# First FFN products in float32 from x itself, with mean and root applied behind them

## What was changed

- **x stays transposed.** `add_products` of the last two steps does not write Y any more. ScalarE copies Y (steps 0 to 5 and the D term) to `Yt`; TensorE makes `YT`, channels by tokens, in banks 6 and 3: the products of step 6 by plain float32 matmuls with the identity, the transpose of `Yt`, and the products of step 7 half by half (`turned`, `last_added`). VectorE multiplies with the gate `sz`, no longer transposed, and adds x, which is now loaded transposed, into `xpT`, half by half. `xpT` has a 129th column of ones.
- **Float32 products.** Gate and up of chunk 0 and gate of chunk 1 are made from `xpT` and the float32 weights in `wgu` (`whole_half`); the column of ones gives each unit's sum of weights. Behind them ScalarE copies these sums (`weight_sums`), and VectorE subtracts mean times sum (`centre`) and multiplies the gate with one over the root (`scale`); for up of chunk 0 the root is multiplied into the routing weights (`weTR`). Mean and root come as rows over the partitions from two transposes (`prow`, `row`).
- **Logits** come from `xpT` ahead of the statistics; the mean is subtracted by sums of the router's weights (`gsum`, two matmuls in the softplus stage), the root enters in the exponential's scale.
- **x transposed back** (`xp`) for statistics and residual; `xn`, `xhi` and `xlo` come later, for all other products.
- **Down.** Only chunk 0 has down in float32; chunk 1 is split like the others. `gate(c)`, `down(c - 3)`, `up(c)` is the order from chunk 3 on.
- **Orders.** ScalarE takes the second `full_decay` of half 1 ahead of `tail`, `hist_decay(s)` behind the own decays of its group, and the weight splits in another order; GpSimd makes both diagonals of step 7 behind `leave_first`; TensorE has `states(1)` ahead of `both_exponents(3)`. Twenty matmuls on zeros go (ten of `keep_pace`, ten of `keep_awake` with `FILL_NORM`).

The diff's core:

```diff
@@ TensorE @@
+            def whole_half(c, w, k, ready):
+                bank = ps[:, w * SUMS + c, :]
+                pe.wait_ge(xp_ready, k + 1)
+                for i in range(CM):
+                    ins = mm(bank[:, i * WIDE:(i + 1) * WIDE], wgu[:, c, w, k, i * P:(i + 1) * P], xpT[:, k, :],
+                             start=(k == i == 0), stop=(k == H - 1), skip_group_check=True)
...
+            whole_half(0, 0, 0, g_ready)
+            for k in range(H):
+                pe.wait_ge(xp_ready, k + 1)
+                ins = nc.tensor.transpose(xp[:, k * P:(k + 1) * P], xpT[:, k, 0:T], ident[:, :])
+            ins.then_inc(xpT_psum, 1)
...
+            whole_half(0, 0, 1, g_ready)
+            whole_half(0, 1, 0, up_ready)
+            pe.wait_ge(x_mean, 1)
+            pe.wait_ge(x_rstd, 1)
...
+            whole_half(0, 1, 1, up_ready)
             pe.wait_ge(xn_ready, 1)
...
+            whole_half(1, 0, 0, g_ready)
+            whole_half(1, 0, 1, g_ready)
...
+            def last_added(h):
+                pe.wait_ge(prod_done, STEPS + h)
+                for k in range(PAIR):
+                    ins = mm(YT(h), ident[:, :], X[:, LATE - PAIR + k, h, :], start=False, stop=True,
+                             skip_group_check=True)
+                ins.then_inc(YT_ready, 1)
@@ VectorE @@
+            for h in range(H):
+                dve.wait_ge(YT_ready, h + 1)
+                nc.vector.scalar_tensor_tensor(YT(h), YT(h), tg[:, 0:1], sz[:, h, :], ALU.mult, ALU.mult).then_inc(yz_ready, 1)
+                dve.wait_ge(yz_ready, h + 1)
+                nc.vector.tensor_tensor(xpT[:, h, 0:T], YT(h), xrs[:, h, :], ALU.add).then_inc(xp_ready, 1)
...
+            def centre(c, w):
+                dve.wait_ge(row_kept, 1)
+                dve.wait_ge(wsum_kept, 2 * c + w + 1)
+                for i in range(CM):
+                    block = blocks(c, w)[:, i, :]
+                    ins = nc.vector.scalar_tensor_tensor(block, row[:, 0, :], wsum[:, 2 * c + w, i:i + 1], block,
+                                                         ALU.mult, ALU.add)
@@ GpSimd @@
-            diagonal(7, 0)
             pool.wait_ge(duT_kept, 1)
             leave_first()
-            diagonal(7, 1)
+            diagonals(7)
@@ ScalarE @@
             full_decay(1, 0)
+            full_decay(1, 1)
             act.wait_ge(tail_psum, 1)
...
-            full_decay(1, 1)
             cut(1)
```

More of the change, by code:

```diff
@@ L615, in silu @@
+            nc.scalar.activation(xhi[:, 1, :], pxT(1), ACT.Copy).then_inc(xhi1_ready, 1)
+            weight_sums(0, 1)
+            nc.scalar.preload_act_table_set("silu_and_others")
+            weight_sums(1, 0)
             def silu(c):
                 act.wait_ge(g_ready, c + 1)
[L617 removed]
+                if c < 2:
+                    act.wait_ge(g_scaled, c + 1)
+                else:
                     act.wait_ge(h_done, c - 1)
[L619 removed]
+                nc.scalar.activation(sg[:, c % 2, :].rearrange("p (i t) -> p i t", i=CM), blocks(c, 0),
+                                     ACT.Silu).then_inc(silu_done, 1)
@@ new lines, in scale @@
+            def scale(c):
+                dve.wait_ge(centred, 2 * c + 1)
+                nc.vector.tensor_tensor(blocks(c, 0), blocks(c, 0), row[:, 1, :].unsqueeze(1).to_broadcast([P, CM, T]),
+                                        ALU.mult).then_inc(g_scaled, 1)
+            centre(0, 0)
+            for k, came in enumerate((xhi0_ready, xhi1_ready)):
+                dve.wait_ge(came, 1)
+                nc.vector.tensor_tensor(xlo[:, k, :], pxT(k), xhi[:, k, :], ALU.subtract).then_inc(xlo_ready, 1)
@@ L843, in _ @@
+            centre(0, 1)
+            hidden(0)
+            centre(1, 0)
+            scale(1)
+            routed_gate(1)
+            hidden(1)
+            for c in range(2, CHUNKS):
+                routed_gate(c)
+                hidden_low(c - 1)
+                hidden(c)
+            hidden_low(CHUNKS - 1)
             dve.wait_ge(down_done, CHUNKS)
@@ L886, in _ @@
                         ins.then_inc(v_ready, 1)
+                if k == 0:
+                    pe.wait_ge(later_in, 16)
+                    pe.wait_ge(minus_set, 1)
+                    for j in range(H):
+                        ins = mm(pgsum, minus_one[:, :].to_broadcast([P, P]), c2("gate", j * E, E), start=(j == 0),
+                                 stop=(j == H - 1))
+                    ins.then_inc(gsum_psum, 1)
             keep_awake(0, 1)
@@ L1043, in _ @@
                 nc.tensor.transpose(pxT(k), xn[:, k * P:(k + 1) * P], ident[:, :]).then_inc(xnT_psum, 1)
-            def logits():
-                pe.wait_ge(xnT_kept, H)
-                for k in range(H):
-                    ins = mm(LG, xnT[:, k, :], c2("gate", k * E, E), start=(k == 0), stop=(k == H - 1))
-                ins.then_inc(lg_ready, 1)
+            whole_half(1, 0, 0, g_ready)
+            whole_half(1, 0, 1, g_ready)
             def gate(c):
@@ L1077, in product_of @@
                                start=(k == 0 and a == 0 and i == 0), stop=False, skip_group_check=True)
-                if c == 0 and w == 0:
-                    logits()
-                for k in reversed(range(H)):
-                    pe.wait_ge(xlo_ready, 2 - k)
+                for k in range(H):
+                    pe.wait_ge(xlo_ready, k + 1)
                     for units in blocks:
-                        ins = mm(bank[:, units], part[:, 0, w, k, units], xlo[:, k, :], start=False, stop=(k == 0),
+                        ins = mm(bank[:, units], part[:, 0, w, k, units], xlo[:, k, :], start=False, stop=(k == H - 1),
                                  skip_group_check=True)
```

342 lines of the change are left out of this document (192 added, 150 removed).

## The computation

```python
x = x + tanh(g_xattn) * ssm(ctx, layernorm(x))       # y = scan(...) + D*u, times silu(z), z = layernorm(x)

def ffn(x):                                          # x is layernorm(x) of the sum above, 256 wide
    router_logits = x @ gate_w.T                     # 32 experts
    masked_w = softmax over the 8 largest, 0 else
    g = einsum('th,eih->tei', x, w_gate_proj)        # 32 x 96 units
    u = einsum('th,eih->tei', x, w_up_proj)
    h = silu(g) * u * masked_w
    return einsum('tei,ehi->th', h, w_down_proj)

x = x + tanh(g_ffn) * ffn(layernorm(x))
```

## Baseline

| | us |
|---|---|
| median of 3 runs | 72.04 (72.03 to 72.08) |
| the profiled execution, whole time | 72.08 |
| its span on the slowest core (69.5 to 70.3 over the cores) | 70.3 |
| scan stage, last part (21.0 to 38.2): TensorE, VectorE, ScalarE, GpSimd busy | 17.12, 15.81, 16.42, 16.13 |
| between the stages (38.2 to 41.9) | 2.95, 2.32, 3.33, 3.70 |
| FFN stage (41.9 to 67.4) | 25.48, 13.77, 15.89, 23.36 |

### One profiled run, no edit

The page is one execution under the profiler, slowest core; times in us unless marked ns, Lnnn a source line. Parts: engine busy times, 40 slices in busy tenths (PEclk is TensorE's granted clock), DMA queues, the critical chain, the costliest instruction groups (busy, mean ns, idle before and its releaser), DMA issues.

```text
span 70.2 us, 1694 instructions; the slowest of 8 cores (69.5 to 70.3 us)
## 1 busy us (share of the span) xinstructions
PE 64.3 (92%) x605; PEld 53.3 (76%) x607; DVE 46.2 (66%) x90; ACT 51.5 (73%) x112; POOL 58.3 (83%) x67
## 2 busy tenths in 40 slices
PE   4999889869999999999999969999999999999930
PEld 1368458546898999999895229999899999999820
DVE  4118993897969999999996565539553538264720
ACT  3367489888999699999999987995084956574200
POOL 2039995789999999999679999999999999999200
PEclk9999999999999999999999999999999999999999
DMA  0989999999989999999820000000000000000002
GB/s 2 217 142 243 279 343 294 350 340 329 299 305 393 335 361 336 301 319 348 327 104 0 0 0 0 0 9 0 0 0 0 9 0 0 0 0 9 0 0 75
DMA packets 2584, 10.65 MB, mean 152 GB/s; under 512 B 520, under 2 KB 1032, under 8 KB 2320
## 3 DMA queue, kind: packets, MB, share of 16 engines
q1 hardware_dynamic: 2432, 10.52, 47.1%
q10 hardware_dynamic: 144, 0.02, 0.2%
HBM read 10.41 MB, written 0.13 MB: 150 GB/s over the span
## 4 chain that ended last, share of the span: by engine, by line
PE 55%; ACT 29%; DVE 8%; issue 4%; POOL 0%; ACTq 0%; DVEq 0%; POOLq 0%
PE ps L1076 15%; ACT dA L519 8%; PE ps L1110 8%; PE ps L1083 8%; PE ps L855 6%; PE ps L951 4%; PE ps L1100 4%; ACT early L536 3%; PE ps L966 3%; ACT ET L513 2%; DVE ch L664 2%; DVE ch L668 2%; ACT ET L530 2%; ACT early L530 2%; ACT L451 2%
## 5 line engine op out<-in xcount | busy, mean ns | idle before, releaser
L328 POOL TENSOR_TENSOR diagA<-ident,Aneg 128x256 f32<-128x256 f32 x14 | 8.2, 612 | 3.6 <-DVE Aneg L656 3.6
L825 DVE TENSOR_TENSOR softplus<-softplus,ps 128x384 f32<-128x384 f32 x8 | 4.4, 552 | 8.8 <-ACT softplus L619 7.1
L855 PE MATMUL ps<-zeros 128*128 128x512 bf16 x24 | 8.4, 464 | 1.1 <-POOL zeros L309 0.9
L519 ACT ACTIVATE dA<-dt,Aneg 128x127 f32<-128x127 f32 x28 | 8.9, 395 | 0.0
L744 DVE TENSOR_TENSOR_SCAN X<-dA,ps 128x512 f32<-128x512 f32 x7 | 8.5, 1216 | 0.5 <-PE ps L966 0.5
L619 ACT ACTIVATE softplus<-ps 128x384 f32<-128x384 f32 x8 | 3.8, 491 | 6.6 <-PE ps L1083 6.5
L370 POOL TENSOR_TENSOR ET<-ET,duT 128x512 f32<-128x512 f32 x6 | 7.6, 1275 | 0.1
L387 POOL TENSOR_TENSOR early<-wgu,early 128x384 f16<-128x384 f32 x8 | 7.2, 916 | 0.0
L966 PEld LDWEIGHTS ps<-Bh,ET 128*128 128x128 f32 x56 | 6.9, 192 | 0.2 <-issue 0.2
L1076 PE MATMUL ps<-xhi,early 128*128 128x128 f16 x96 | 6.7, 219 | 0.3 <-ACT xhi L609 0.3
L966 PE MATMUL ps<-Bh,ET 128*128 128x1 f32 x56 | 6.9, 244 | 0.0
(11 more groups left out here) (158 smaller groups left out, 165.0 us busy)
## 6 DMA issues: line engine op xcount, KB each, us to landing
wgu<-w_gu SPq DMA_DIRECT2D x8, 768.0 KB, 17.6
wd<-w_dn SPq DMA_DIRECT2D x2, 1536.0 KB, 19.5
pk<-first SPq DMA_DIRECT2D x1, 257.5 KB, 3.1
xzs<-xz SPq DMA_DIRECT2D x1, 256.0 KB, 4.5
pk<-later SPq DMA_DIRECT2D x1, 193.0 KB, 5.1
xrs<-xr SPq DMA_DIRECT2D x1, 128.0 KB, 15.7
out<-softplus SPq DMA_DIRECT2D x1, 128.0 KB, 1.9
ident<-eye SPq DMA_DIRECT2D x1, 64.0 KB, 3.0
```

The source lines that it names most:

```text
L328: nc.gpsimd.tensor_tensor(diagA[:, h, i:i + PAIR, :], ident[:, :].unsqueeze(1).to_broadcast([P, PAIR, P]), Aneg[:, h * NS + PAIR * s:h * N ...
L519: ins = nc.scalar.activation(dA[:, n - PAIR, h, 1:], dt[:, h, T + 1:], ACT.Exp, scale=Aneg[:, h * NS + n:h * NS + n + 1])
L855: ins = mm(ps[:, bank, :], zeros[:, :].to_broadcast([P, P]), zeros[:, :].to_broadcast([P, 512]), start=True, stop=True, skip_group_check=True)
```

## Timing with the edit

The edit saved 2.3% of the run time.

The changed kernel takes **70.38 us** (70.28 to 70.50, 4 runs) against 72.06 before (72.03 to 72.11, 4 runs). The ratio is 0.977, with a 95% interval of 0.975 to 0.978: 1.7 us faster, where 2.5 had been forecast. The profiled execution took 70.50 us with a span of 68.7 on the slowest core, the one before 72.08 and 70.3.

What follows compares the result with a forecast made beforehand. TensorE was taken to bound the last stage and VectorE to pace the scan stage. 0.65 + 3.15 - 1.29 = 2.51 us off 72.04 gave 69.5 us, range 68.9 to 70.9.

Steps and rivals of the forecast that it cites:

- rival B: Scan stage: GpSimd and ScalarE pace it and the 0.65 are lost, giving 70.2 us; chance 0.17.
- Rival C: Handover to the FFN: queues hold TensorE, steps late by 0.3 to 1.5 us, middle 70.5; chance 0.20.
- 0.65 us** are kept: Scan stage: of 0.94 us gained at scan 1, 0.65 remain, the last scan starting at 34.97 instead of 35.62.
- 3.15 us earlier: From the last product on: the first FFN matmul starts at 38.76 instead of 41.91, without counting the scan stage's gain.
- the third: TensorE's work in the last stage: float32 products and transposes, less what goes, add 1.29 us.
- near 20.0: Scan stage's start: scan 1 begins near 20.0 instead of 20.94, 0.94 us earlier.
- 0.18 late: GpSimd in the scan stage: starts 0.39 earlier, does 0.57 more, so is 0.18 us late from there on.
- about 0.9 and 0.15 of latency: Before the last scan: time for `states(7)` and its latency after `leave_both(7)` ends, making the states ready at 34.97.
- my 0.61: After the last product: TensorE's two matmuls adding the first half, 0.45 us, plus 0.16 latency before VectorE goes on.
- The handover's covers: Before and early in the FFN: every small step is ready before TensorE wants it, some by only 0.1 to 0.2 us.
- Rival E: TensorE: its granted clock falls to 1.2 GHz because fills of 36 to 41 us are gone; slower, chance 0.06.

Runs made afterwards that it cites:

- e9: The kernel before with the three moves at the scan stage's head and each `hist_decay` behind its group's own decays on ScalarE: 71.77 us, ratio 0.995.
- e1: The changed kernel with three head moves of the scan stage undone (diagonal, second full decay, `states(1)`): 70.62 us, ratio 0.979.
- e3: The changed kernel without the six matmuls on zeros between the products of step 4 and the C rows of step 6: 70.66 us, ratio 0.981.
- e7: The changed kernel with the float32 gate product of chunk 1 made twice: 71.77 us, ratio 0.997 to the kernel before.
- e2: The changed kernel with one diagonal of step 7 put back ahead of `leave_first`: 70.12 us, ratio 0.974.
- e4: The changed kernel with both edits of e2 and e3: 70.58 us, ratio 0.980.
- e8: The changed kernel with e2's diagonal, `hist_decay(7)` ahead of own decays, one split behind `leave_both(7)`, six fills behind `states(7)`: 69.81 us, ratio 0.969.
- e11: e8 with the six matmuls on zeros back ahead of the C rows: 70.02 us, ratio 0.971.

## Review

### Why the prediction was right, and where it was not

The direction, the time within the range, and the mechanism hold: TensorE bounds the last stage, products on x itself start before the statistics, and they cost less than they bring. The forecast itself, 69.5 with its own range to 69.9, was missed by 0.9 us; 70.38 lies in the stated range because that took in rivals B and C. Three terms were mis-sized. The step that failed most is the first, "**0.65 us** are kept" of the scan stage; the second, "3.15 us earlier", was short by 0.35, and the third by 0.08.

- **Scan stage, 0.65 forecast, 0.14 in the trace of the changed kernel** (0.33 by the medians of e9, 0.24 by e1). The start was nearly right: scan 1 at 20.16 for "near 20.0". That GpSimd would then pace the last states was in the prediction, but with 0.18 late; it was 0.34, as its first multiplication began at 17.81 and not at 17.65: it was held by ScalarE's exponential and not, as I had it, by `diagD`, and the diagonals followed. That gives 0.17 of the 0.51 missed. The rest is in the distance from GpSimd's end to the last scan: 1.05 in the sum ("about 0.9 and 0.15 of latency"), 1.39 in the trace, 0.28 until `states(7)` starts, 1.00 for it, 0.11 until the scan. Of the 0.28 the fills are 0.13 (e3). I read the fills as cover and not as a queue, and counted one latency where there are two; the trace of before showed 0.31 and 1.01 for the first two.
- **Last scan to first product.** The distance was forecast to shrink by 3.15 and shrank by 2.80 (6.29 before, 35.62 to 41.91; 3.49 after, 35.48 to 38.97). The chain's rows give the difference. From the start of the added products to VectorE's first operation it is 0.86 (37.28 to 38.14: 0.73 for the four records, 0.13 until VectorE starts) for my 0.61. VectorE's two operations take 0.69 together as forecast, and TensorE starts 0.14 after them instead of 0.05. No run tells these apart further.
- **TensorE's added work, 1.29 forecast, 1.37 in the trace.** A float32 product was 1.36 forecast; e7 gives 1.39 by the medians and 1.34 by its rows. The six transposes took 0.65 for 0.72. The first half product took 0.75 (38.97 to 39.72) and the two from 40.30 to 41.72 took 1.42, for 0.68 and 1.36.
- **The handover's covers held.** The root was there at 41.40 for a transpose that started at 41.72; xlo ended at 44.78, wanted at 44.84. Rival C did not happen in the changed kernel, with 0.06 us to spare at the tightest place, though its middle, 70.5, is as near to 70.38 as rival B's 70.2. B's mechanism is the one that the runs show, in part: GpSimd pacing the end of the stage (e2, e4, e8), together with the fills (e3, e11).
- **Rival E** (clock) did not happen either, but it was near: six fills fewer bring it on some core in every one of eight runs (e3, e4). A chance of 0.06 would not have been fair for twenty-six fills gone.

The Trainium skill ("TensorE: Matmul & The Clock Gate", section "What's actually happening") says that activity releases the throttle. The return in e3 agrees: TensorE was busy for 2.00 of 2 us at 0.50 (36 to 38), and the clock was back at 1.00 from 40 on. Ahead of the fall it had been busy for 1.65 of 2 us (32 to 34), but cores with the same gap kept 1.00, so these runs do not show what brings the fall on one core and not on the next.

### What to carry to other kernels

When a bottleneck engine's head start is traced through a pipeline, follow it to the last round, and list for the last wait all that stands ahead of the releasing instruction in its engine's queue, fills included. Fills are worth keeping and worth moving: behind the instruction that others wait for, they cost 0.2 us less than ahead of it (e8, e11), and the clock stayed at 0.994 or more in all four executions of e8. A linear operation can go ahead of a normalisation, with mean and scale applied to its result, and on an engine that is the bound this pays as soon as the wait it fills is longer than what the wider type costs.

### What the runs showed that I had not expected

- The clock of single cores fell in every run of e3 and e4, when TensorE's gaps between 32 and 35 us grew by six 0.11 us fills; other cores with the same program and the same gaps kept it. One fall to 0.50 for about 3 us cost the core 0.5 us of span (68.9 against 68.3 to 68.5): in that stretch a core at 1.00 has waits to give, TensorE being busy for 1.70 of 2 us from 36 to 38.
- Three of the four moves of the scan stage alone made the kernel slower by 0.36 us, and the fourth, each `hist_decay` behind the own decays of its group on ScalarE, turned that into 0.33 faster.
- A float32 matmul of 129 columns costs the same 0.112 per record as one of 128 (0.45 for four): the odd width has no price here.
